# A pre-norm attention layer on eight cores: the normalized rows of each batch in a place of their own, Wo split earlier, projections on other slots

## The chip, the cores and the metric

The kernel runs on the 8 cores of one Trainium2 chip, each core on its own 2 of the 16 batch entries, with no exchange between cores. The time is device microseconds of the slowest core. Before the change three executions gave a median of 242.09 us (lowest 240.35).

## What is computed

```python
h = jnp.maximum(_layernorm(x, axis=-1), 0.0)
q = heads(h @ Wq + bq); k = heads(h @ Wk + bk); v = heads(h @ Wv + bv)
scores = jnp.einsum('bhqd,bhkd->bhqk', q, k) * scale
scores = jnp.where(adj[:, None] == 0, -jnp.inf, scores)
attn = jax.nn.softmax(scores, axis=-1)
out = jnp.einsum('bhqk,bhkd->bhqd', attn, v)
x = x + out.transpose(0, 2, 1, 3).reshape(b, s, D_MODEL) @ Wo + bo
```

x is 16 x 512 x 512 in float32, with 16 heads of 32; adj is an int32 mask of 16 x 512 x 512.

## The kernel before

Work is written by hand for each engine: every engine has one list of instructions that it goes through in order, and semaphores tie the lists together.

A core's 2 batches x 16 heads x 4 tiles of 128 query rows make 32 slots. A unit is one batch's group of four heads; unit u has the slots 4u to 4u+3, one for each tile. Batch 0 is units 0 to 3 (slots 0 to 15), batch 1 units 4 to 7. In slot n:

- TensorE makes the four heads' scores (`scores`, L786, 12 matmuls), transposes probabilities of slot n-1 for heads 2 and 3 (`transpose_probs`, L797) into two ring banks, then does what the tables give to this slot, then in even slots n >= 4 the product of probabilities and values (`values`, L826) for pair p = (n-4)/2, which is slots 2p and 2p+1. The scores of slot n+1 wait until VectorE has read all four scores of slot n.
- VectorE masks and takes the row maximum per head (L567), then transposes heads 0 and 1 in blocks of 32 x 32 (L585).
- ScalarE takes the exponentials (L457) and copies the ring banks out (L467).
- SP, after every odd slot, issues 16 transfers (L280) that put the 32 x 32 blocks of a pair where they belong for `values`. It issues all other loads and stores as well, in one order.

Matmuls are done in three parts of high and low halves: a value is rounded to its high half (`_hi`), and what is left is its low half (`_lo`). Both halves are in float32r.

`WORK_AT` says which projection TensorE makes in which slot into the work bank: q and k of a unit and v of a row tile (12 matmuls of 128x512 each), later the products with Wo: "o" for the four row tiles of batch 0, "p" for half the product of three tiles of batch 1. Slots 8, 9, 14, 23 and 26 have none. `SIDE_AT` gives what goes into the ring banks: v, "h" (the four transposes of one tile of batch 1's normalized rows) and "d" (the transposes of a unit's reciprocals). A ring bank is used again once its last content was copied out.

Batch 1's rows: VectorE makes statistics (`STATS_AT`), POOL the power for the standard deviation, VectorE applies them (`APPLY_AT`, L675), TensorE transposes (L722), ScalarE rounds to `h_hi` (L413), and VectorE subtracts for `h_lo` (L539). There is one `h_hi`, so ScalarE waits for batch 0's last projection k3 (slot 7) ahead of the first tile of batch 1.

After a unit: VectorE multiplies values by reciprocals (`scale_values`, L606), POOL adds the bias (L334), ScalarE rounds (L474), and POOL subtracts (L338). POOL does the last two steps of its own in one function, `attention_tail`, in slots 7, 11, ..., 31. In slots 20 to 23 POOL also splits the four chunks of Wo (L389, L391), and after each slot with a q or k projection it splits that (L349, L351). The first product with Wo, o0, is in slot 24 and waits for all four chunks; the wait for batch 0's attention is for the count of `attn_ready`.

SP loads batch 1's mask behind the blocks of pair 4 (slot 9), and Wo behind those of pair 7 (slot 15).

Of the kernel before, what the change touches and what calls it, by code (L numbers as in the profile page):

```python
# [5 lines left out]
ALU = mybir.AluOpType  # L6
ACT = mybir.ActivationFunctionType
F32 = mybir.dt.float32
F32R = mybir.dt.float32r
# [3 lines left out]
P = 128  # L13
# [11 lines left out]
T = 4  # L25
# [10 lines left out]
WORK_AT = {0: ("q", 1), 1: ("k", 1), 2: ("v", 2), 3: ("v", 3), 4: ("q", 2), 5: ("k", 2), 6: ("q", 3),  # L36
# [14 lines left out]

SIDE_AT = {2: [("v", 0)], 3: [("v", 1)], 8: [("h", 4), ("h", 5)], 9: [("h", 6), ("h", 7)]}
for _u in range(UNITS - 1):
# [16 lines left out]
VECTOR_COPIES = (0, 1)  # L70
OUTPUT_WEIGHTS_AT = {20: 0, 21: 1, 22: 2, 23: 3}
RESIDUAL_AT = {9: 0, 10: 1, 12: 2, 13: 3}
LAST_RESIDUAL_AT = {26: 0, 27: 1, 28: 2, 29: 3}
STATS_AT = {4: (0, 1), 5: (2, 3)}
APPLY_AT = {6: (0, 1), 7: (2, 3)}
WEIGHTS_HI = {"q": 2, "k": 3, "v": 4}
# [6 lines left out]
def build_kernel(nc, x, adj, Wq, bq, Wk, bk, Wv, bv, Wo, bo, out):  # L83
# [5 lines left out]
    with ExitStack() as ctx:  # L89
# [15 lines left out]
        K_HI, K_LO, Q_HI, Q_LO = range(4)  # L105
        h_hi = sb("h_hi", [P, C, S], F32R)
        h_lo = sb("h_lo", [P, C, S], F32R)
        v_sb = sb("v_sb", [P, B, T, D], F32)
# [10 lines left out]
        attn = sb("attn", [P, 2, S], F32)  # L119
        attn_hi = sb("attn_hi", [P, G, S], F32R)  # L120
        attn_lo = sb("attn_lo", [P, G, S], F32R)
        recip_t = sb("recip_t", [P, S], F32)
# [90 lines left out]
        def attn_parts(b):  # L213
            return (h_hi, h_lo) if b == B - 1 else (attn_hi, attn_lo)

# [24 lines left out]
        def _(sp):  # L240
# [29 lines left out]
            for n in range(BLOCK_SLOTS):  # L270
                if n == 16:
                    sp.wait_ge(mask_ready, 2 * T)
                    sp.dma_start(staged("o"), Wo.rearrange("(c p) n -> p c n", p=P)).then_inc(w_in["o"], DMA)
                if n % 2 == 1:
                    pair = n // 2
                    sp.wait_ge(blocks_ready, len(BLOCK_HEADS) * (n + 1))
                    wait(sp, value_done, pair - 1)
                    for quad in range(T):
                        for a in range(T):
                            sp.dma_start(  # L280
                                blocks_t[quad * DH:(quad + 1) * DH, pair % 2, a, :, :, :, :].rearrange(
                                    "p s y h i -> p (s y h i)"),
                                blocks[a * DH:(a + 1) * DH, pair % 2, quad, :, :, :, :].rearrange(
                                    "p s y h i -> p (s y h i)")).then_inc(blocks_in[pair % 2][quad], DMA)
                if n == 6:
                    sp.wait_ge(mask_ready, T)
                    load_residual(0)
                if n == 10:
                    sp.wait_ge(ring_full, ring_number(("h", 7)) + 1)
                    load_adj(1)  # L290
                if n == 24:
                    sp.wait_ge(w_split["o"], T)
                    load_residual(1)
# [6 lines left out]
        def _(pool):  # L300
# [28 lines left out]

            def attention_tail(u):  # L330

                g = u % G
                pool.wait_ge(attn_scaled, u + 1)
                pool.tensor_scalar(attn[:, u % 2, :], attn[:, u % 2, :], bias["v"][:, g:g + 1], None,  # L334
                                   ALU.add).then_inc(attn_biased, 1)
                pool.wait_ge(attn_hi_ready, u + 1)
                hi, lo = attn_parts(u // G)
                pool.tensor_tensor(lo[:, g, :], attn[:, u % 2, :], hi[:, g, :], ALU.subtract).then_inc(attn_ready, 1)  # L338
# [32 lines left out]
            for n in range(SLOTS):  # L371
                if n - 1 in WORK_AT:
                    work(WORK_AT[n - 1])
                if n == 6:

                    pool.wait_ge(ln_step, 2 * (2 * T + 1))
                    pool.tensor_tensor(rstd[:, :], var_eps[:, :], minus_half[:, :], ALU.pow).then_inc(rstd_ready, 1)
                if n >= T and n % T == 0:
                    spread_reciprocals(n // T - 1)
                if n >= 7 and n % T == 3:  # L380
                    attention_tail((n - 7) // T)
                if n in RESIDUAL_AT:
                    residual_bias(0, RESIDUAL_AT[n], res_in, res_ready)
                if n in OUTPUT_WEIGHTS_AT:

                    c = OUTPUT_WEIGHTS_AT[n]
                    pool.wait_ge(w_in["o"], DMA)
                    pool.wait_ge(work_full, WORK.index(("v", 7)) + 1)
                    pool.tensor_copy(w_hi["o"][:, c, :], staged("o")[:, c, :]).then_inc(output_hi_done, 1)  # L389
                    pool.wait_ge(output_hi_done, c + 1)  # L390
                    pool.tensor_tensor(w_lo["o"][:, c, :], staged("o")[:, c, :], w_hi["o"][:, c, :],  # L391
                                       ALU.subtract).then_inc(w_split["o"], 1)
                if n in LAST_RESIDUAL_AT:
                    residual_bias(1, LAST_RESIDUAL_AT[n], last_res_in, last_res_ready)
            work(WORK_AT[SLOTS - 1])

        @block.scalar
        def _(act):
# [12 lines left out]
            def rows_hi(nth, from_):  # L411
                cols = slice((nth % T) * P, (nth % T + 1) * P)
                act.activation(h_hi[:, :, cols], from_[:, :].rearrange("p (c n) -> p c n", c=C),  # L413
                               ACT.Relu).then_inc(h_hi_ready, 1)
# [13 lines left out]
            def side(item):  # L428
                kind, nth = item
                act.wait_ge(ring_full, ring_number(item) + 1)  # L430
                if kind == "v":
                    copy_v(nth, ring_bank_of(item))
                if kind == "h":

                    act.wait_ge(work_full, WORK.index(("k", 3)) + 1)
                    rows_hi(nth, ring_bank_of(item))
                if kind == "d":
                    copy_recip(nth)
# [31 lines left out]
            def attention_hi(u):  # L470
                if u == G:
                    act.wait_ge(work_full, WORK.index(("k", 7)) + 1)
                act.wait_ge(attn_biased, u + 1)
# [43 lines left out]
        def _(dve):  # L517
# [18 lines left out]
            def rows_lo(nth, from_):  # L536
                cols = slice((nth % T) * P, (nth % T + 1) * P)
                dve.wait_ge(h_hi_ready, nth + 1)
                dve.scalar_tensor_tensor(h_lo[:, :, cols], from_[:, :].rearrange("p (c n) -> p c n", c=C), 0.0,  # L539
                                         h_hi[:, :, cols], ALU.max, ALU.subtract).then_inc(h_split, 1)  # L540

# [101 lines left out]
            for n in range(SLOTS):  # L643
                maximum(n, 0)
                maximum(n, 1)
                for kind, nth in SIDE_AT.get(n, []):
                    if kind == "h":
                        rows_lo(nth, ring_bank_of((kind, nth)))
                maximum(n, 2)
                maximum(n, 3)  # L650
                if n == 0:
# [41 lines left out]
        def _(pe):  # L693
# [8 lines left out]
            def product(item, to, part=None):  # L702
                kind, nth = item
                if kind in "qk":
                    cols = slice((nth % G) * P, (nth % G + 1) * P)
                    hi, lo = w_hi[kind], w_lo[kind]
                    return project(to, [pair for c in range(C) for pair in
                                        ((hi[:, c, cols], h_hi[:, c, :]), (hi[:, c, cols], h_lo[:, c, :]),
                                         (lo[:, c, cols], h_hi[:, c, :]))], part)
                cols = slice((nth % T) * P, (nth % T + 1) * P)  # L710
                if kind == "v":
                    w, (left, right) = "v", (h_hi, h_lo)
                else:
# [127 lines left out]
            def first_product(kind, to):  # L841
# [5 lines left out]
                for c in range(C):  # L847
                    pe.matmul(to[:, :], hi[:, c, 0:P], h_hi[:, c, :], start=(c == 0), stop=False)
                if kind == "q":
                    pe.wait_ge(h_split, T)  # L850
                for c in range(C):
                    pe.matmul(to[:, :], hi[:, c, 0:P], h_lo[:, c, :], start=False, stop=False)
                pe.wait_ge(w_split[kind], SPLITS[kind])
                for c in range(C):
                    mm = pe.matmul(to[:, :], lo[:, c, 0:P], h_hi[:, c, :], start=False, stop=(c == C - 1))
                mm.then_inc(work_full, 1)
# [89 lines left out]
```

## Time and profile before

| | |
|---|---|
| median of the runs | 242.09 us |
| the profiled execution | 242.86 us |
| its span on the slowest core (core 3) | 241.1 us |
| spans of the 8 cores | 236.9 to 241.1 us |
| TensorE busy | 211.5 us, 88% |
| VectorE busy | 157.4 us, 65% |
| ScalarE busy | 161.8 us, 67% |
| POOL busy | 89.0 us, 37% |
| DMA, share of 16 engines | 43.4% |

The span runs from the first to the last instruction of the core. Busy time of TensorE is that of matmuls whose ends are modelled; its granted clock (PEclk) is a share of full speed, 1.00 or 0.50 at any moment, and a mean over a stretch. SP's issuing instructions are not counted as busy anywhere. All rows are of core 3.

### The profile page before, as it was taken

To read this page: it belongs to the slowest core of one execution; us is meant where nothing else is said; L and a number is where in the kernel's file an instruction comes from. 1 tells how busy PE (TensorE), PEld (TensorE's weight loads), DVE (VectorE), ACT (ScalarE), POOL (GpSimd) and SP (SyncE) were. 2 spreads that over 40 slices of the span, in tenths; PEclk is the share of its full clock that TensorE was granted. 3 is DMA by queue.
4 is the path that set the end of the run, shared out by engine and by line. 5 is a ranking of instruction groups with operands and counts; after the bars stand their busy time and mean duration, and the time that the engine had idled before them with its cause. 6 is when DMAs were issued, how large, how long until landed. Compare 5 with 4: busy or idle time off the path is not lost.

```text
span 241.1 us, 5067 instructions; the slowest of 8 cores (236.9 to 241.1 us)
## 1 busy us (share of the span) xinstructions
PE 211.5 (88%) x1705; PEld 151.2 (63%) x1705; DVE 157.4 (65%) x391; ACT 161.8 (67%) x380; POOL 89.0 (37%) x88
## 2 busy tenths in 40 slices
PE   6779789899997749998899999999509999999994
PEld 6567457576765428675576777676306667676673
DVE  2794794627978866557987658584920679484624
ACT  2543877556888767593989787796840689596730
POOL 2353333004342270337203053399361142682240
PEclk9959999999999997999799999999756999999999
DMA  6999203342147513484243468443346034360004
GB/s 143 341 229 281 97 1 82 97 108 69 44 108 195 143 38 84 117 205 113 53 105 89 105 194 162 103 103 94 85 108 183 36 93 106 90 220 24 0 3 174
DMA packets 17682, 27.88 MB, mean 116 GB/s; under 512 B 4204, under 2 KB 4216, under 8 KB 17656
## 3 DMA queue, kind: packets, MB, share of 16 engines
q1 hardware_dynamic: 17656, 27.55, 43.4%
q8 instruction: 14, 0.23, 0.4%
q14 instruction: 12, 0.10, 0.1%
HBM read 10.75 MB, written 2.10 MB: 53 GB/s over the span
## 4 chain that ended last, share of the span: by engine, by line
PE 64%; ACT 9%; DVE 7%; issue 5%; POOL 2%; DVEq 0%; ACTq 0%; POOLq 0%
PE work L699 24%; PE ring L797 12%; PE value L826 11%; PE score L786 10%; ACT probs L457 5%; DVE probs L567 3%; PE ring L699 2%; ACT probs_t L467 2%; PE ring L759 2%; DVE blocks L585 1%; PE score L834 1%; PE score L837 1%; PE score L835 1%; POOL attn L334 1%; DVE h_lo L539 1%
## 5 line engine op out<-in xcount | busy, mean ns | idle before, releaser
L567 DVE CUSTOM_DVE_ANT_0 probs<-score,mask_q 128x512 f32<-128x512 f32 x128 | 80.7, 685 | 48.3 <-PE score L786 45.5
L457 ACT ACTIVATE probs<-probs,top 128x512 f32<-128x512 f32 x128 | 91.8, 722 | 9.0 <-DVE top L567 9.0
L467 ACT COPY probs_t<-ring 128x512 f32<-128x512 f32 x64 | 37.1, 581 | 32.2 <-PE ring L797 32.2
L797 PE MATMUL ring<-identf,probs 128*128 128x128 f32 x288 | 42.5, 290 | 1.0 <-ACT probs L457 0.6
L797 PEld LDWEIGHTS ring<-identf,probs 128*128 128x128 f32 x288 | 32.5, 146 | 15.8 <-ACT probs L457 8.1
L786 PE MATMUL score<-qk 32*128 32x512 f32 x384 | 31.8, 433 | 9.8 <-DVE top L567 9.8
L585 DVE STREAM_TRANSPOSE blocks<-probs 128x512 f32<-128x512 f32 x56 | 36.7, 689 | 0.6 <-ACT probs L457 0.5
L826 PE MATMUL value<-blocks_t,v_sb 128*32 128x256 f32 x256 | 31.5, 389 | 0.0
L826 PE MATMUL value<-probs_t,v_sb 128*32 128x256 f32 x256 | 31.4, 389 | 0.0
L786 PEld LDWEIGHTS score<-qk 32*128 32x128 f32 x384 | 16.1, 184 | 22.5 <-issue 11.3
L457 ACT ACTIVATION_READ_ACCUMULATOR probs<-probs,top 128x1 f32 x128 | 24.6, 192 | 0.0
L334 POOL TENSOR_SCALAR attn<-attn,bias_all 128x512 f32<-128x512 f32 x7 | 11.0, 1566 | 31.2 <-DVE attn L606 31.2
L826 PEld LDWEIGHTS value<-blocks_t,v_sb 128*32 128x32 f32 x256 | 13.7, 111 | 12.8 <-issue 4.7
L349 POOL CAST qk<-full 128x512 fp32r<-128x512 f32 x14 | 8.6, 611 | 29.1 <-ACT full L450 29.1
L351 POOL TENSOR_TENSOR qk<-full,qk 128x512 fp32r<-128x512 f32 x14 | 18.1, 1294 | 1.1
L826 PEld LDWEIGHTS value<-probs_t,v_sb 128*32 128x32 f32 x256 | 13.7, 111 | 0.0
L699 PE MATMUL work<-wv_hi,attn_hi 128*128 128x512 f32 x16 | 7.7, 478 | 6.2 <-POOL wv_lo L391 6.2
L699 PE MATMUL work<-wv_hi,h_hi 128*128 128x512 f32 x30 | 12.4, 413 | 0.8 <-ACT v_sb L422 0.8
L338 POOL TENSOR_TENSOR attn_lo<-attn,attn_hi 128x512 fp32r<-128x512 f32 x4 | 5.1, 1280 | 19.1 <-ACT attn_hi L474 19.1
L699 PE MATMUL work<-wv_hi,h_lo 128*128 128x512 f32 x30 | 11.8, 392 | 0.0
L699 PE MATMUL work<-wv_lo,h_hi 128*128 128x512 f32 x30 | 11.8, 392 | 0.0
L699 PE MATMUL work<-h_hi,wq_hi 128*128 128x512 f32 x28 | 11.7, 419 | 0.0
(127 smaller groups left out, 352.7 us busy)
## 6 DMA issues: line engine op xcount, KB each, us to landing
blocks_t<-blocks SPq DMA_DIRECT2D x224, 64.0 KB, 2.0
x_sb<-in_x_dram SPq DMA_DIRECT2D x12, 256.0 KB, 4.7
probs<-in_L_gnn_Wq_dram SPq DMA_DIRECT2D x2, 512.0 KB, 7.2
probs<-in_L_gnn_Wk_dram SPq DMA_DIRECT2D x1, 1024.0 KB, 11.1
res<-in_adj_dram SPq DMA_DIRECT2D x4, 256.0 KB, 9.7
probs_t<-in_L_gnn_Wv_dram SPq DMA_DIRECT2D x1, 1024.0 KB, 14.7
res<-in_x_dram SPq DMA_DIRECT2D x4, 256.0 KB, 4.1
x_sb<-in_adj_dram SPq DMA_DIRECT2D x4, 256.0 KB, 3.7
```

The source lines that it names most:

```text
L334: pool.tensor_scalar(attn[:, u % 2, :], attn[:, u % 2, :], bias["v"][:, g:g + 1], None, ALU.add).then_inc(attn_biased, 1)
L338: pool.tensor_tensor(lo[:, g, :], attn[:, u % 2, :], hi[:, g, :], ALU.subtract).then_inc(attn_ready, 1)
L349: pool.tensor_copy(qk[:, nth % QK_SLOTS, hi, :], kept(item)).then_inc(qk_hi_ready, 1)
L351: pool.tensor_tensor(qk[:, nth % QK_SLOTS, lo, :], kept(item), qk[:, nth % QK_SLOTS, hi, :], ALU.subtract).then_inc(qk_split, 1)
L457: act.activation(probs[:, n % 2, j, :], probs[:, n % 2, j, :], ACT.Exp, bias=top[:, n, j:j + 1], scale=-1.0, accum_out=sums[:, n, j:j + 1] ...
L467: act.copy(probs_t[:, (n // 2) % 2, j - 2, :, (n % 2) * P:(n % 2 + 1) * P], ring_bank_of(item)[:, :].rearrange("p (c n) -> p c n", c=T)).t ...
L567: dve.tensor_tensor_reduce(probs[:, n % 2, j, :], score_bank[j][:, :], mask_q[:, n % T, :], -SCALE, POS_MAX, ALU.add, ALU.min, top[:, n, j ...
L585: dve.transpose(blocks[:, n // 2 % 2, :, n % 2, :, j, :].rearrange("p x y i -> p y x i"), probs[:, n % 2, j, :].rearrange("p (y x i) -> p ...
L699: mm = pe.matmul(to[:, :], lhs, rhs, start=(n == 0), stop=(n == len(pairs) - 1))
L786: mm = pe.matmul(score_bank[j][:, :], qk[head, u % QK_SLOTS, a, rows], qk[head, u % QK_SLOTS, b, :], start=(i == 0), stop=(i == 2))
L797: mm = pe.transpose(to[:, c * P:(c + 1) * P], probs[:, n % 2, j, c * P:(c + 1) * P], identf[:, :])
L826: mm = pe.matmul(value_bank[DH * j:DH * (j + 1), cols], v_sb[:, u // G, c, h * DH:(h + 1) * DH], transposed(pair, j, c), start=(c == 0), s ...
```

## The change

- `h_hi` and `h_lo` become one pair for each batch. `attn_hi` and `attn_lo` are gone: the attention of a batch is written over that batch's rows once its last k projection has run. So batch 1's rows no longer wait for batch 0's projections.
- Batch 1's four row tiles, two at a time in slots 8 and 9 before, go one at a time to slots 5, 6, 7 and 8; statistics go to slots 2 and 3, applications to 4 and 5. VectorE's step for a tile stands behind all four maxima of the slot instead of between them.
- The slots without a projection are now 8, 12, 18, 22 and 26.
- POOL splits Wo in slots 18 to 21, and `attention_tail` is two functions: the bias stays where it was, the subtraction goes to the end of the next slot's list (8, 12, ..., 28, and the end of the program).
- SP loads batch 1's mask ahead of the blocks of pair 4, and Wo ahead of those of pair 7.

```diff
-           7: ("k", 3), 10: ("q", 4), 11: ("k", 4), 12: ("v", 4), 13: ("v", 5), 15: ("v", 6), 16: ("v", 7),
-           17: ("q", 5), 18: ("k", 5), 19: ("q", 6), 20: ("k", 6), 21: ("q", 7), 22: ("k", 7), 24: ("o", 0),
+           7: ("k", 3), 9: ("q", 4), 10: ("k", 4), 11: ("v", 4), 13: ("v", 5), 14: ("v", 6), 15: ("v", 7),
+           16: ("q", 5), 17: ("k", 5), 19: ("q", 6), 20: ("k", 6), 21: ("q", 7), 23: ("k", 7), 24: ("o", 0),
...
-SIDE_AT = {2: [("v", 0)], 3: [("v", 1)], 8: [("h", 4), ("h", 5)], 9: [("h", 6), ("h", 7)]}
+SIDE_AT = {2: [("v", 0)], 3: [("v", 1)], 5: [("h", 4)], 6: [("h", 5)], 7: [("h", 6)], 8: [("h", 7)]}
...
-OUTPUT_WEIGHTS_AT = {20: 0, 21: 1, 22: 2, 23: 3}
+OUTPUT_WEIGHTS_AT = {18: 0, 19: 1, 20: 2, 21: 3}
...
-STATS_AT = {4: (0, 1), 5: (2, 3)}
-APPLY_AT = {6: (0, 1), 7: (2, 3)}
+STATS_AT = {2: (0, 1), 3: (2, 3)}
+APPLY_AT = {4: (0, 1), 5: (2, 3)}
...
-        h_hi = sb("h_hi", [P, C, S], F32R)
-        h_lo = sb("h_lo", [P, C, S], F32R)
+        h_hi = [sb(f"h{b}_hi", [P, C, S], F32R) for b in range(B)]
+        h_lo = [sb(f"h{b}_lo", [P, C, S], F32R) for b in range(B)]
...
-            return (h_hi, h_lo) if b == B - 1 else (attn_hi, attn_lo)
+            return h_hi[b], h_lo[b]
...
             for n in range(BLOCK_SLOTS):
-                if n == 16:
+                if n == 9:
+                    sp.wait_ge(ring_full, ring_number(("h", 7)) + 1)
+                    load_adj(1)
+                if n == 15:
                     sp.wait_ge(mask_ready, 2 * T)
                     sp.dma_start(staged("o"), Wo.rearrange("(c p) n -> p c n", p=P)).then_inc(w_in["o"], DMA)
...
-                if n == 10:
-                    sp.wait_ge(ring_full, ring_number(("h", 7)) + 1)
-                    load_adj(1)
...
-            def attention_tail(u):
-
+            def attention_bias(u):
                 g = u % G
                 pool.wait_ge(attn_scaled, u + 1)
                 pool.tensor_scalar(attn[:, u % 2, :], attn[:, u % 2, :], bias["v"][:, g:g + 1], None,
                                    ALU.add).then_inc(attn_biased, 1)
+
+            def attention_lo(u):
+
+                g = u % G
                 pool.wait_ge(attn_hi_ready, u + 1)
...
-                if n == 6:
+                if n == 4:
...
                 if n >= 7 and n % T == 3:
-                    attention_tail((n - 7) // T)
+                    attention_bias((n - 7) // T)
...
+                if n >= 8 and n % T == 0:
+                    attention_lo((n - 8) // T)
...
             work(WORK_AT[SLOTS - 1])
+            attention_lo(UNITS - 2)
...
-
-                    act.wait_ge(work_full, WORK.index(("k", 3)) + 1)
                     rows_hi(nth, ring_bank_of(item))
...
-                if u == G:
-                    act.wait_ge(work_full, WORK.index(("k", 7)) + 1)
+                if u % G == 0:
+
+                    act.wait_ge(work_full, WORK.index(("k", u + G - 1)) + 1)
...
+                maximum(n, 2)
+                maximum(n, 3)
                 for kind, nth in SIDE_AT.get(n, []):
                     if kind == "h":
                         rows_lo(nth, ring_bank_of((kind, nth)))
-                maximum(n, 2)
-                maximum(n, 3)
```

SP's list from the first blocks on (each pair has 16 block transfers; the three loads between them are the residual of batch 0 into `res`, the mask of batch 1 into `x_sb`, then Wo into `x_sb`), the lines of before with - and those of the change with +:

```order
-L280 DMA blocks_t<-blocks 32x512 x48
+L283 DMA blocks_t<-blocks 32x512 x48
 L247 DMA res<-in_x_dram 128x512 x4
-L280 DMA blocks_t<-blocks 32x512 x32
+L283 DMA blocks_t<-blocks 32x512 x16
 L243 DMA x_sb<-in_adj_dram 128x512 x4
-L280 DMA blocks_t<-blocks 32x512 x48
-L273 DMA x_sb<-in_L_gnn_Wo_dram 128x4x512
-L280 DMA blocks_t<-blocks 32x512 x64
+L283 DMA blocks_t<-blocks 32x512 x48
+L276 DMA x_sb<-in_L_gnn_Wo_dram 128x4x512
+L283 DMA blocks_t<-blocks 32x512 x80
```

The mask and Wo each stand one pair of blocks (16 transfers) further ahead.

POOL's list of before from k7's split (the first two rows) to the first two sums for batch 0's output (the last row), slots 23 to 26; `wv_hi` and `wv_lo` hold Wo here, and `h_lo` the low half of unit 4's attention:

```order
L349 CAST qk<-full 128x512
L351 TENSOR_TENSOR qk<-full,qk 128x512
L334 TENSOR_SCALAR attn<-attn,bias_all 128x512
L338 TENSOR_TENSOR h_lo<-attn,h_hi 128x512
L389 CAST wv_hi<-x_sb 128x512
L391 TENSOR_TENSOR wv_lo<-x_sb,wv_hi 128x512
L327 COPY recip_wide<-recip 128x512
L356 TENSOR_TENSOR res<-full,res 128x512 x2
```

And of the change, from Wo's last chunk in slot 21 (the next two rows split q7, the two behind the bias k7):

```order
L392 CAST wv_hi<-x_sb 128x512
L394 TENSOR_TENSOR wv_lo<-x_sb,wv_hi 128x512
L352 CAST qk<-full 128x512
L354 TENSOR_TENSOR qk<-full,qk 128x512
L333 TENSOR_SCALAR attn<-attn,bias_all 128x512
L352 CAST qk<-full 128x512
L354 TENSOR_TENSOR qk<-full,qk 128x512
L327 COPY recip_wide<-recip 128x512
L341 TENSOR_TENSOR h_lo<-attn,h_hi 128x512
L359 TENSOR_TENSOR res<-full,res 128x512 x2
```

Wo's last chunk no longer stands behind the subtraction of unit 4's attention, and that subtraction now stands behind the spread of the reciprocals (`recip_wide`).

VectorE's list at the end of slot 7 of before, from the last maximum (`top`) on to the first maximum of slot 8:

```order
L567 ISA top 128x1
L606 TENSOR_TENSOR attn<-value,recip_t 128x512
L585 STREAM_TRANSPOSE blocks<-probs 128x4x4x32 x2
L675 TENSOR_SCALAR x_sb<-x_sb,moments,rstd 128x512 x2
L567 ISA probs,top<-score,mask_q 128x512
```

And of the change, the same place:

```order
L572 ISA top 128x1
L544 SCALAR_TENSOR_TENSOR h_lo<-ring,h_hi 128x4x128
L611 TENSOR_TENSOR attn<-value,recip_t 128x512
L590 STREAM_TRANSPOSE blocks<-probs 128x4x4x32 x2
L572 ISA probs,top<-score,mask_q 128x512
```

A tile's low half came in ahead of the block transposes, and the applications left from behind them.

## Rows read from the trace of the kernel before

**Rows 1.** Stretches: length, busy us (count) of each engine, PEclk, DMA share, GB/s.

```profile
57.91:74.26 16.35, 16.35 (x137) 11.95 (x134) 13.57 (x38) 12.60 (x31) 6.59 (x8) 1.00 0.28 70
74.26:89.15 14.89, 8.49 (x90) 5.31 (x90) 10.81 (x28) 11.09 (x28) 7.38 (x7) 1.00 0.51 138
89.15:102.40 13.25, 13.25 (x101) 9.67 (x102) 8.56 (x22) 9.03 (x24) 2.19 (x3) 0.87 0.36 90
102.40:121.30 18.90, 17.45 (x153) 11.33 (x152) 14.87 (x36) 14.64 (x39) 7.48 (x7) 0.91 0.50 123
121.30:167.08 45.78, 45.78 (x396) 32.78 (x393) 31.84 (x86) 38.01 (x93) 21.14 (x22) 1.00 0.50 122
167.08:170.90 3.82, 2.00 (x24) 1.38 (x21) 2.67 (x9) 2.22 (x5) 2.42 (x3) 1.00 0.37 91
170.90:187.27 16.37, 10.19 (x65) 6.83 (x65) 5.57 (x14) 6.68 (x18) 6.29 (x6) 0.58 0.49 132
191.94:196.69 4.75, 4.42 (x58) 2.71 (x57) 3.82 (x11) 4.44 (x14) 2.54 (x2) 1.00 0.33 83
```

**Rows 2.** Chain that ended last: start us, us, what (slots 20, 22, 24, 28, 29).

```profile
148.94 0.91 PE score L786 x12
149.85 1.02 PE ring L797 x8
150.87 2.75 PE work L699 x12
153.62 1.86 PE value L826 x32
...
164.85 0.44 PE ring L759 x4
...
171.46 1.56 POOL attn L334
...
178.91 1.27 POOL wv_lo L391
180.22 5.26 PE work L699 x12
...
206.14 1.86 PE value L826 x32
...
209.03 0.90 PE score L786 x8
```

**Rows 3.** SP's timeline: start us, us, instruction, count; then the page's DMA issues (KB, us to landing).

```profile
62.83 9.78 SPq L280 DMA_DIRECT2D blocks_t<-blocks  x16
...
100.65 2.00 SPq L243 DMA_DIRECT2D x_sb<-in_adj_dram  x4
...
138.13 0.57 SPq L273 DMA_DIRECT2D x_sb<-in_L_gnn_Wo_dram  x1
138.79 32.36 SPq L280 DMA_DIRECT2D blocks_t<-blocks  x48
...
blocks_t<-blocks SPq DMA_DIRECT2D x224, 64.0 KB, 2.0
```

**Rows 4.** Timelines of VectorE, TensorE and ScalarE, slots 7, 8 and 12 (idle before, releaser).

```profile
73.77 1.29 DVE L585 STREAM_TRANSPOSE blocks<-probs 128x512 f32<-128x512 f32 x2
...
76.59 0.63 PE L722 MATMUL ring<-identf,x_sb 128*128 128x128 f32 x4 [0.33 <-ACT probs_t L467]
...
79.42 1.29 DVE L539 SCALAR_TENSOR_TENSOR h_lo<-ring,h_hi 128x512 fp32r<-128x512 f32 x2 [1.94 <-ACT h_hi L413]
...
82.07 0.60 ACT L474 CAST attn_hi<-attn 128x512 fp32r<-128x512 f32 x1
...
109.71 1.55 DVE L550 TENSOR_SCALAR mask_q<-x_sb 128x512 bf16<-128x512 int32 x1 [3.63 <-DMA x_sb<-in_adj_dram]
```

**Rows 5.** POOL's timeline in slots 28 and 29.

```profile
206.75 1.28 POOL L338 TENSOR_TENSOR h_lo<-attn,h_hi 128x512 fp32r<-128x512 f32 x1 [4.12 <-ACT h_hi L474]
...
210.46 0.61 POOL L327 COPY recip_wide<-recip 128x512 f32<-128x512 f32 x1
```

More of the change, by code:

```diff
@@ L119, in build_kernel @@
         attn = sb("attn", [P, 2, S], F32)
-        attn_hi = sb("attn_hi", [P, G, S], F32R)
-        attn_lo = sb("attn_lo", [P, G, S], F32R)
         recip_t = sb("recip_t", [P, S], F32)
@@ L412, in rows_hi @@
                 cols = slice((nth % T) * P, (nth % T + 1) * P)
-                act.activation(h_hi[:, :, cols], from_[:, :].rearrange("p (c n) -> p c n", c=C),
+                act.activation(h_hi[nth // T][:, :, cols], from_[:, :].rearrange("p (c n) -> p c n", c=C),
                                ACT.Relu).then_inc(h_hi_ready, 1)
@@ L538, in rows_lo @@
                 dve.wait_ge(h_hi_ready, nth + 1)
-                dve.scalar_tensor_tensor(h_lo[:, :, cols], from_[:, :].rearrange("p (c n) -> p c n", c=C), 0.0,
-                                         h_hi[:, :, cols], ALU.max, ALU.subtract).then_inc(h_split, 1)
+                dve.scalar_tensor_tensor(h_lo[nth // T][:, :, cols], from_[:, :].rearrange("p (c n) -> p c n", c=C),
+                                         0.0, h_hi[nth // T][:, :, cols], ALU.max, ALU.subtract).then_inc(h_split, 1)
             def qk_lo(kind, u, from_):
@@ L706, in product @@
                     hi, lo = w_hi[kind], w_lo[kind]
+                    high, low = h_hi[nth // G], h_lo[nth // G]
                     return project(to, [pair for c in range(C) for pair in
-                                        ((hi[:, c, cols], h_hi[:, c, :]), (hi[:, c, cols], h_lo[:, c, :]),
-                                         (lo[:, c, cols], h_hi[:, c, :]))], part)
+                                        ((hi[:, c, cols], high[:, c, :]), (hi[:, c, cols], low[:, c, :]),
+                                         (lo[:, c, cols], high[:, c, :]))], part)
                 cols = slice((nth % T) * P, (nth % T + 1) * P)
                 if kind == "v":
-                    w, (left, right) = "v", (h_hi, h_lo)
+                    w, (left, right) = "v", (h_hi[nth // T], h_lo[nth // T])
                 else:
@@ L847, in first_product @@
                 for c in range(C):
-                    pe.matmul(to[:, :], hi[:, c, 0:P], h_hi[:, c, :], start=(c == 0), stop=False)
+                    pe.matmul(to[:, :], hi[:, c, 0:P], h_hi[0][:, c, :], start=(c == 0), stop=False)
                 if kind == "q":
@@ L851, in first_product @@
                 for c in range(C):
-                    pe.matmul(to[:, :], hi[:, c, 0:P], h_lo[:, c, :], start=False, stop=False)
+                    pe.matmul(to[:, :], hi[:, c, 0:P], h_lo[0][:, c, :], start=False, stop=False)
                 pe.wait_ge(w_split[kind], SPLITS[kind])
                 for c in range(C):
-                    mm = pe.matmul(to[:, :], lo[:, c, 0:P], h_hi[:, c, :], start=False, stop=(c == C - 1))
+                    mm = pe.matmul(to[:, :], lo[:, c, 0:P], h_hi[0][:, c, :], start=False, stop=(c == C - 1))
                 mm.then_inc(work_full, 1)
```

## The prediction

> **What bounds the kernel now.** I read the stretches first, then the chain of waits, then SP's timeline. A slot at full clock is a run of TensorE pieces without a hole [rows 2]: scores 0.91 us, two transposes of probabilities 1.02, a projection of twelve matmuls 2.75, in even slots the values 1.86, and once per unit the reciprocals' transposes 0.44. So an odd slot with a projection is 4.68, an even one 6.54, with reciprocals 6.98. The stretches [rows 1] show where the slots are longer than this: slots 8 and 9 take 14.89 us with TensorE busy for 8.49, slots 12 to 14 take 18.90 at a granted clock of 0.91, and slot 24 takes 16.37 at 0.58, where the pieces make 6.54. Slots 15 to 22 (45.78) have no hole at all. Slot 23, with no projection, takes 3.82 with TensorE busy for 2.00: there VectorE's four maxima set the length.
>
> In slot 24 the chain [rows 2] tells why: POOL adds the bias to unit 4's attention at 171.46, then waits for ScalarE's rounding and subtracts, and only then splits the last chunk of Wo (178.91). TensorE's product with Wo starts at 180.22, and its twelve matmuls take 5.26 instead of 2.75: half clock (1.2 of 2.4 GHz), after TensorE has waited.
>
> SP is the second thing that is nearly full. Each pair of slots needs 16 block transfers, and 48 of them, issued without a break, took 32.36 us: 10.79 a pair [rows 3]. A pair of slots with two projections lasts 11.22. That is little room, and it is there only because the slots are long.
>
> **The change, part by part.** First TensorE alone, as if SP were free. Nothing is added to its work, so I redo the slot lengths.
>
> Slots 5 to 7 each get one row tile's four transposes: 0.44 (the shape of the reciprocals') and a wait for ScalarE's copy out of the same ring bank, 0.33 in the nearest row [rows 4], 0.85 with the start. 16.35 becomes 18.9 (+2.55). LayerNorm's statistics go to slots 2 and 3, where VectorE waits for TensorE anyway. Its applications go to slots 4 and 5: the next maximum can be late by about 1 us, which a 6.54 us slot covers; in a 3.85 us slot it would show in full.
>
> Slot 8 keeps one such tile and no projection: 0.91 + 1.02 + 0.85 + 1.86, about 4.7. VectorE now does its four maxima before it waits for the rounding of the tile, so the next scores are free in time; in before it waited 1.94 us between the maxima [rows 4]. Slot 9 is 4.68 with q4, plus a wait for ScalarE: in a comparable slot without projection ScalarE is busy 4.44 of 4.75 us [rows 1], and slot 8 adds a tile's rounding (about 0.5) and the attention's, 0.60 [rows 4], 5.5 in all against 4.7. I take 0.8 (between 0 and 1.6). Slots 8 and 9: 10.2 for 14.89 (-4.7). Slots 10 and 11 lose the half clock that followed the hole: 11.66 for 13.25 (-1.6).
>
> Slots 12 to 14: slot 12 has no projection, 3.85 as in slot 23 but with the values inside; slot 13 is 4.68 and 0.7 of the same ScalarE wait; slot 14 is full, 6.98. The wait of 3.63 for the second mask [rows 4] goes, as its load is now issued before pair 4's blocks. 16.2 for 18.90 (-2.7).
>
> Slots 15 to 22: the projections leave slots 18 and 22, which are even, where values and reciprocals fill what VectorE needs: 4.75, as slot 26 is now [rows 1]. Four odd slots of 4.68, two of 6.54 and two of 4.75 make 41.3 for 45.78 (-4.5). Slot 23 gets k7 (4.68), and slot 24 loses its wait: Wo's four chunks are split in POOL's slots 18 to 21, and the subtraction of unit 4's attention stands behind k7's split, so no projection of batch 0 is behind it. 11.22 for 20.19 (-9.0). If the clock did not recover it would be 2.5 less.
>
> One wait is added. The subtraction of unit 5's attention now stands behind POOL's spread of the reciprocals in slot 28. Before it ran at 206.75 and the spread at 210.46 [rows 5]; behind the spread's 0.61, and 0.3 earlier since other steps went ahead, it starts near 210.8, takes 1.28 and ends near 212.1. p0 in slot 29 waits for it, and could start two pieces after the scores of 209.03 [rows 2], near 211. Queued behind p0 are the transposes of slot 29. I take +0.9 (0 to 1.3).
>
> TensorE alone: 2.55 - 4.7 - 1.6 - 2.7 - 4.5 - 9.0 = -20.0. The profiled execution took 242.86 us, 1.8 more than its span of 241.1 (the median of the runs is 242.09). 242.86 - 20.0 + 0.9 = **223.8**.
>
> Now SP. The bytes and the 224 block transfers stay, but pair 3's now start when slot 7's block transposes end: 75.06 in before [rows 4], 1.7 later for two longer slots and 1.4 for the tile's VectorE step in front (0.65, and the wait for ScalarE), so 78.2. From there to the landing of pair 12, whose values run in slot 28, SP has ten pairs (10 x 10.79 = 107.9), the second mask 2.00, Wo 0.57 [rows 3], the second residual (four loads like the mask's, 2.0), about 0.2 of gaps and 2.0 for the last landing [rows 3]. 78.2 + 107.9 + 4.8 + 2.0 = 192.9. TensorE alone would come to these values 20.0 earlier than the 206.14 of before [rows 2], at 186.1. So SP is late by 6.8 us there. It is late from pair 4 on: the mask's four loads now stand ahead of its blocks, which end at 78.2 + 10.8 + 2.1 + 10.8 + 2.0 = 103.9, while slot 12, free of a projection, wants them near 100.5. Later pairs find SP busy, because pairs of slots with a free slot last 9.4 us, less than 10.79. After slot 28 only one more pair is needed, in slot 30, and its landing (about 203.8) meets TensorE there near 205.
>
> The price of a pair is bounded by rows: 9.78 for the fastest [rows 3] gives 10 us less and SP is hidden; 11.0 gives 2 us more. I take 10.79, as it is from pairs in a row, which is the state to come. Sum: 242.86 - 20.0 + 6.8 + 0.9 = **230.5**.
>
> What a DMA costs its issuer is 0.67 us in that row (32.36 / 48), against 2.0 from issue to landing [rows 3]. The Trainium skill ("DMA: Bandwidth & Descriptors", Issuing engines are not separate DMA queues) calls the sequencer's time to initiate a DMA usually small relative to the DMA itself; by that SP costs nothing and the sum is 223.8. Its page "Perfetto Trace Analysis" (What "DMA-bound" means) names a solid issuing track as a bound of its own, as SP's is from 138.79 to 171.15; by that it is 230.5.
>
> **Rivals.**
> (a) SP stays hidden: 223.8. For it: single pairs at 9.78, and no values of before ever waited for blocks. Against: 10.79 over three pairs in a row. It needs pairs under 10.1.
> (b) More waits than counted: TensorE's wait for pair 4's blocks, about 3.4 us, lowers the clock as the hole before slot 10 did (slots 10 and 11: 0.87, 1.6 us lost), and a second wait or a late pair 3 adds 2 to 3 us that nothing covers. A late pair 3 moves everything behind it one for one. 235.
> (c) The change does not remove slot 24's wait: Wo, whose load stands behind SP's late pair 6, comes late for POOL's slot 18, and the four splits (about 2 us each) slip behind attention's steps again. Then some 9 us return: 239.5. Against: Wo is issued near 124, by the count above in slot 16, two slots before its first split and eight before its use.
> (d) Slower than before: repeated short waits for blocks, one per pair, keep the clock at half. In slots 12 to 27 TensorE has 83 us of work at full clock. 16.4 us must be lost to reach 247 from 230.5, and the 6.8 of SP's lateness covers as much first, so 23 us of that work would have to run at half clock, 46 us long. For it: 13.7 us at half in slot 24 (16.37 at 0.58). Against: slot 23 idles for 1.8 us of its 3.82 and is still at 1.00 [rows 1], and the waits to come are mostly shorter.
>
> **How the numbers follow.** SP-bound as worked out 0.60, by its own price 227 to 234; (a) 0.22; (b) 0.12; (c) 0.04; (d) 0.02. The prediction is 230.5. The range 223 to 237 holds (a), the first and (b). A measurement here tells about 2%, so faster means under 237.2: all of the first and (a), 0.11 of (b), 0.93 in all; within 2% the rest of (b) and (c), 0.05; slower 0.02.
>
> **What will show it.** Slot 24 without TensorE's wait for POOL's wv_lo, at a clock near 1. SP's blocks back to back from pair 3 (near 78) to pair 12. TensorE's values waiting for blocks in slot 12, by some 3 us, and in slots 22, 26 and 28 by about 1; if they wait for nothing, (a) holds. Slots 5 to 7 0.85 longer each. p0 in slot 29 waiting for POOL's h_lo. I am wrong if pair 3 starts after 81, if a hole of over 2 us stands elsewhere, or if the end is not set by SP though it is above 226.

## The result, and the profile after

Before, the median was 241.25 us over four runs (240.35 to 242.09, and one of 510.56); after, it is **232.6 us** (231.92 to 233.15). The ratio is 0.9637, with a 95% interval of 0.9601 to 0.9674: 3.6% faster. The forecast was 230.5, or 4.8% under 242.09. The profiled execution took 233.15 us; its span on the slowest core is 231.4, and 225.3 on the fastest. In what follows the ratios are of executions in the chip's usual, faster state alone, while the medians are of all executions and lie up to 0.4 us above those of the fast ones (`e_half_issues`: 225.65, and 225.29 for the fast ones). The rows below are of the slowest core, core 2. The line numbers of the changed kernel are a few higher than before.

The page of the changed kernel, busy time, TensorE's granted clock and the chain that ended last:

```profile
PE 203.9 (88%) x1705; PEld 145.6 (63%) x1705; DVE 155.9 (67%) x391; ACT 161.2 (70%) x380; POOL 89.7 (39%) x88
...
PEclk9999999999999999999999999999999997999999
...
SPq 37%; PE 27%; issue 9%; ACT 7%; DMA 3%; DVE 2%; POOL 2%; POOLq 0%; ACTq 0%; DVEq 0%
```

SP's issuing now has the largest share of the chain, and the clock dips in one place only.

The stretches, with the columns of [rows 1]. They are slots 5 to 7, 8 and 9, 10 and 11, 12 to 14, 15 to 22, 23, 24, 28, and 29:

```profile
57.80:77.02 19.22, 18.23 (x150) 13.19 (x146) 13.52 (x34) 14.52 (x35) 5.54 (x6) 1.00 0.29 69
77.02:86.94 9.92, 9.33 (x91) 6.19 (x90) 9.20 (x25) 8.98 (x24) 6.57 (x6) 1.00 0.59 168
86.94:98.60 11.66, 11.66 (x101) 8.44 (x100) 7.62 (x21) 9.32 (x24) 5.38 (x6) 1.00 0.61 170
98.60:116.82 18.22, 15.53 (x153) 10.94 (x153) 13.70 (x36) 14.91 (x39) 5.63 (x5) 1.00 0.41 100
116.82:160.62 43.80, 40.80 (x372) 28.69 (x369) 31.95 (x85) 35.88 (x89) 23.52 (x24) 1.00 0.49 119
160.62:165.31 4.69, 4.69 (x36) 3.50 (x32) 3.54 (x10) 3.69 (x12) 0.31 (x1) 1.00 0.32 76
165.31:172.42 7.11, 6.61 (x66) 4.63 (x66) 4.78 (x13) 6.26 (x17) 3.54 (x4) 1.00 0.43 104
187.13:198.43 11.30, 9.28 (x74) 5.95 (x74) 3.67 (x11) 6.16 (x17) 5.25 (x4) 0.85 0.41 100
198.43:203.96 5.53, 4.45 (x35) 3.33 (x34) 3.98 (x12) 3.94 (x11) 4.35 (x5) 1.00 0.41 100
```

Slot 24 takes 7.11 where [rows 1] has 16.37. Slots 8 to 11 take 21.58 for 28.14. Longer than TensorE's pieces make them are above all slots 12 to 14, 15 to 22, 28 and 29; slot 24 still has a wait of 0.5.

What TensorE waited for in the changed kernel (us in total, times, longest):

```profile
PE value L832 <- DMA blocks_t<-blocks: 7.0, 4, 2.7
...
PE work L704 <- POOL h_lo L341: 1.1, 1, 1.1
```

POOL's `wv_lo`, for which slot 24 waited in [rows 2], is gone from this list. The block transfers, which no values of before waited for, lead it. SP's timeline says why (start, us, instruction, count):

```profile
78.52 10.01 SPq L283 DMA_DIRECT2D blocks_t<-blocks  x16
88.57 2.03 SPq L243 DMA_DIRECT2D x_sb<-in_adj_dram  x4
90.70 32.03 SPq L283 DMA_DIRECT2D blocks_t<-blocks  x48
122.78 0.64 SPq L276 DMA_DIRECT2D x_sb<-in_L_gnn_Wo_dram  x1
123.52 55.51 SPq L283 DMA_DIRECT2D blocks_t<-blocks  x80
179.07 2.04 SPq L247 DMA_DIRECT2D x_sb<-in_x_dram  x4
181.21 21.98 SPq L283 DMA_DIRECT2D blocks_t<-blocks  x32
```

From pair 3 at 78.52 SP issues without a break worth naming until pair 13 is out at 203.19. Pair 12's last issue ends half way through the last row, at 192.16, and TensorE's values for it start at 193.90.

### The profile page after: what moved, and what is told of

Its sections match the earlier page's. It is cut to its first block, busy times and chain, and to the rows that moved or that the text cites. A ratio compares the mean times of both kernels' runs of the same rounds, so it can differ in the third digit from the quotient of the medians.

```text
span 231.4 us, 5064 instructions; the slowest of 8 cores (225.3 to 231.4 us)
## 1 busy us (share of the span) xinstructions
PE 203.9 (88%) x1705; PEld 145.6 (63%) x1705; DVE 155.9 (67%) x391; ACT 161.2 (70%) x380; POOL 89.7 (39%) x88
## 2 busy tenths in 40 slices
DMA packets 17682, 27.88 MB, mean 120 GB/s; under 512 B 4204, under 2 KB 4216, under 8 KB 17656
## 4 chain that ended last, share of the span: by engine, by line
SPq 37%; PE 27%; issue 9%; ACT 7%; DMA 3%; DVE 2%; POOL 2%; POOLq 0%; ACTq 0%; DVEq 0%
SPq L283 35%; PE work L704 9%; PE ring L803 4%; ACT probs L461 4%; PE score L792 4%; PE value L832 3%; DMA x_sb<-in_x_dram 3%; PE ring L704 3%; ACT probs_t L471 3%; PE score L840 1%; PE ring L728 1%; PE score L843 1%; PE score L841 1%; SPq L243 1%; SPq L247 1%
## 5 line engine op out<-in xcount | busy, mean ns | idle before, releaser
L803 PE MATMUL ring<-identf,probs 128*128 128x128 f32 x288 | 40.1, 280 | 0.9 <-ACT probs L461 0.6
L803 PEld LDWEIGHTS ring<-identf,probs 128*128 128x128 f32 x288 | 30.9, 141 | 15.1 <-issue 8.7
L832 PE MATMUL value<-probs_t,v_sb 128*32 128x256 f32 x256 | 32.4, 397 | 0.0
L832 PEld LDWEIGHTS value<-blocks_t,v_sb 128*32 128x32 f32 x256 | 15.1, 113 | 20.1 <-issue 11.6
L792 PEld LDWEIGHTS score<-qk 32*128 32x128 f32 x384 | 16.0, 183 | 16.2 <-issue 10.7
L704 PE MATMUL work<-wv_hi,h_hi 128*128 128x512 f32 x46 | 19.0, 413 | 1.9 <-POOL h_lo L341 1.1
L704 PE MATMUL work<-wv_hi,h_lo 128*128 128x512 f32 x46 | 18.1, 392 | 0.0
L704 PE MATMUL work<-wv_lo,h_hi 128*128 128x512 f32 x46 | 18.0, 391 | 0.0
L327 POOL COPY recip_wide<-recip 128x512 f32<-128x512 f32 x7 | 4.4, 633 | 28.1 <-DVE recip L605 28.0
L580 DVE COPY blocks_t<-ring 128x512 f32<-128x512 f32 x8 | 5.3, 687 | 11.7 <-PE ring L803 11.7
L704 PE MATMUL work<-h_hi,wk_hi 128*128 128x512 f32 x28 | 11.5, 412 | 0.0
```

Source lines behind the costliest of these rows:

```text
L704: mm = pe.matmul(to[:, :], lhs, rhs, start=(n == 0), stop=(n == len(pairs) - 1))
L792: mm = pe.matmul(score_bank[j][:, :], qk[head, u % QK_SLOTS, a, rows], qk[head, u % QK_SLOTS, b, :], start=(i == 0), stop=(i == 2))
L803: mm = pe.transpose(to[:, c * P:(c + 1) * P], probs[:, n % 2, j, c * P:(c + 1) * P], identf[:, :])
L832: mm = pe.matmul(value_bank[DH * j:DH * (j + 1), cols], v_sb[:, u // G, c, h * DH:(h + 1) * DH], transposed(pair, j, c), start=(c == 0), s ...
```

## The experiments

All ran against the kernel before on the same chip, whose medians there were 241.31 to 242.12; ratios are to it. Edits are to the changed kernel unless it is said that they are to the kernel before.

### Which part carries the gain

**Wo split late again** (e_wo_late). The rest of the change stays; Wo's chunks and attention's subtraction go back to their old places.

```diff
-OUTPUT_WEIGHTS_AT = {18: 0, 19: 1, 20: 2, 21: 3}
+OUTPUT_WEIGHTS_AT = {20: 0, 21: 1, 22: 2, 23: 3}
...
+                    attention_lo((n - 7) // T)
...
-                if n >= 8 and n % T == 0:
-                    attention_lo((n - 8) // T)
```

> The changed kernel with Wo's part undone on POOL: splits in slots 20 to 23, and the attention's two steps together as before. Slot 24 waits again, some 9.3 us more than now. My theory: in that time SP catches up, the waits for blocks in slots 26 and 28 (about 3.5 us with the half clock behind them) and p0's wait go, so it costs 4.5 to 5.5, 237 to 238 us. Rival, the waits are independent of each other: 232.6 + 9.3 = 242.

237.67 us, ratio 0.9808 (0.9746 to 0.9869). TensorE's waits in it:

```profile
PE work L702 <- POOL wv_lo L395: 6.6, 1, 6.6
...
PE value L830 <- DMA blocks_t<-blocks: 3.0, 1, 3.0
```

Slot 24 is 15.88 us again, at a granted clock of 0.68:

```profile
165.90:181.78 15.88, 9.29 (x66) 6.06 (x66) 4.70 (x13) 6.39 (x17) 7.86 (x8) 0.68 0.50 134
```

With TensorE held up there, SP catches up: slots 26 and 28 wait for no block.

**Wo's part alone** (e_wo_alone), put into the kernel before:

```diff
-OUTPUT_WEIGHTS_AT = {20: 0, 21: 1, 22: 2, 23: 3}
+OUTPUT_WEIGHTS_AT = {18: 0, 19: 1, 20: 2, 21: 3}
...
-                if n == 16:
+                if n == 15:
...
+                if n >= 8 and n % T == 0:
+                    attention_lo((n - 8) // T)
...
```

> The kernel before, with only Wo's part of the change: Wo's load one pair of blocks earlier, its four splits in POOL's slots 18 to 21, and the subtraction of a unit's attention behind the spread in the next slot. Rows, statistics, projections and the mask's load stay where they were. If SP's list of block transfers takes what the other parts give (my theory), this part alone gives nearly all: slot 24 falls from 16.4 to about 6.6 us, p0 waits 0.9, pair 12's blocks land near 197 just when the values want them, 234 to 235 us. If the parts simply add up and the whole change's gain of 8.6 us is shared in proportion to the -9.0 of -20.0 that the prediction gave to slots 23 and 24, it gives half of it, 237 to 238.

234.72 us, ratio 0.9675 (0.9615 to 0.9734). This one part gives 7.4 of the some 9 us. The three others together add 2.1 by the medians, which are of different chips, and 0.9 by the ratios (0.9675 and 0.9637, whose intervals overlap), though slots 5 to 22 alone are 6.35 us shorter (109.17 in the first five of [rows 1], 102.82 after).

### What SP's issuing costs

**Half as many block transfers, each twice as large** (e_half_issues). This kernel leaves out the move of blocks to other partitions, so its attention is not the reference's, and only its time is read:

```diff
-                        for a in range(T):
+                        for a in range(0, T, 2):
...
-                                blocks[a * DH:(a + 1) * DH, pair % 2, quad, :, :, :, :].rearrange(
-                                    "p s y h i -> p (s y h i)")).then_inc(blocks_in[pair % 2][quad], DMA)
+                                blocks[quad * DH:(quad + 1) * DH, pair % 2, a:a + 2, :, :, :, :].rearrange(
+                                    "p a s y h i -> p (a s y h i)")).then_inc(blocks_in[pair % 2][quad], DMA)
...
```

> The changed kernel with 8 transfers of 32 x 1024 for a pair instead of 16 of 32 x 512: the same bytes into the same tile, but blocks stay on their own partitions, so the attention's values are not the reference's. SP's issues are halved, 5.4 us a pair. My theory: TensorE alone sets the time, as summed in the prediction, 223.8, between 223 and 226. Rival, the DMA engines or the bytes set it: 231 to 233, no change against the changed kernel.

225.65 us, ratio 0.9307 (0.9248 to 0.9365). Its stretches, slots 5 to 7, 8 and 9, 10 and 11, 12 to 14, 15 to 22, 23 with 24, and 28:

```profile
58.79:78.01 19.22, 18.23 (x148) 13.19 (x145) 13.53 (x34) 14.53 (x35) 5.55 (x6) 1.00 0.43 111
78.01:87.92 9.91, 9.33 (x90) 6.20 (x90) 9.19 (x25) 8.97 (x24) 6.58 (x6) 1.00 0.65 163
87.92:99.58 11.66, 11.66 (x101) 8.44 (x100) 7.62 (x21) 9.33 (x24) 5.39 (x6) 1.00 0.52 133
99.58:115.97 16.39, 15.74 (x154) 10.71 (x153) 13.94 (x36) 14.82 (x39) 5.84 (x5) 1.00 0.59 130
115.97:157.29 41.32, 40.66 (x374) 28.32 (x370) 31.62 (x85) 35.29 (x88) 23.55 (x24) 1.00 0.51 121
157.29:168.50 11.21, 11.21 (x100) 7.92 (x96) 8.39 (x23) 10.57 (x27) 4.94 (x5) 1.00 0.52 118
...
182.62:190.19 7.57, 7.57 (x75) 5.30 (x74) 3.67 (x11) 6.17 (x17) 3.78 (x3) 1.00 0.60 133
```

The bytes are the same (27.86 MB against 27.88), and no value waits for a block. SP's issues of one pair:

```profile
79.50 5.06 SPq L283 DMA_DIRECT2D blocks_t<-blocks  x8
```

That is 0.63 us for a transfer of 128 KB, against 10.01 / 16 = 0.63 for one of 64 KB. So the price is one of issues, not of bytes; the mask's four loads of 256 KB in the changed kernel's timeline, 2.03 us for all, cost no more each.

**A quarter of the issues moved to POOL** (e_pool_quad):

```diff
-                    for quad in range(T):
+                    for quad in range(T - 1):
...
+            def last_quad(pair):
+                pool.wait_ge(blocks_ready, len(BLOCK_HEADS) * (2 * pair + 2))
+                wait(pool, value_done, pair - 1)
+                for a in range(T):
+                    pool.dma_start(
...
```

> The changed kernel with 4 of each pair's 16 block transfers (those into the last 32 partitions) issued by POOL; the other loads stay with SP. A pair costs SP 12 x 0.67 = 8.1 us and POOL about 4 x 0.55 = 2.2. My theory, SP's issue time is the bound: TensorE alone sets the time, as with half the issues, 224.5 to 227 us. Rival, seen in the run with loads on POOL: transfers of a second issuer get between and land late, so most of the wait stays, 229 to 232.

224.76 us, ratio 0.9318 (0.9288 to 0.9348). Pair 3 in its SP and POOL timelines:

```profile
80.13 7.31 SPq L283 DMA_DIRECT2D blocks_t<-blocks  x12
...
82.45 2.03 POOL L378 DMA_DIRECT2D blocks_t<-blocks  x4
```

SP's pair is 7.31 us, and slots 15 to 22 take 41.32 as above. The rest of the transfers, the bytes and the waits in the program are those of the changed kernel: 232.6 - 224.8 = 7.8 us is what SP's issuing cost it.

**The same in the kernel before** (e_before_quad), to see whether SP cost anything there:

> The kernel before with 4 of each pair's 16 block transfers issued by POOL. My theory: before the change SP's issues cost little, as TensorE's own waits leave them room; only the mask's load, behind pair 4, lands some 2.5 us earlier and takes up to 3 us of the wait in slots 12 to 14 on the cores that have it. 239.5 to 242 against 241.3. Rival, SP's issues always cost what they cost in the changed kernel (8 us): 233.

241.18 us, ratio 0.9983 (0.9944 to 1.0021): nothing. SP became a bound only when TensorE got faster.

**Wo's part and POOL's quarter in the kernel before** (e_wo_quad), to price the three other parts with SP out of the way:

> The kernel before with Wo's part of the change alone and with 4 of 16 block transfers issued by POOL. With SP free the prediction's slot lengths give 242.9 - 9.8 (slot 24) - 2.9 (slots 13 and 14 without the mask's wait) + 0.9 (p0) = 231.1: 230 to 232. If so, the rows, the projections' new slots and the mask's place are worth 5 to 7 us more with SP free (224.8 with all parts), but only 2 with SP as it is (234.7 against 232.6).

234.51 us, ratio 0.9731 (0.9673 to 0.979); that expectation missed by about 3 us. Its stretches (slots 8 and 9, 10 and 11, 23, 24) show where:

```profile
73.82:89.47 15.65, 9.92 (x89) 5.88 (x88) 11.30 (x28) 11.11 (x27) 8.30 (x10) 0.87 0.34 99
89.47:103.92 14.45, 14.45 (x100) 10.55 (x100) 8.57 (x22) 9.04 (x24) 5.49 (x8) 0.79 0.52 145
165.68:169.50 3.82, 2.00 (x24) 1.38 (x21) 2.67 (x9) 2.22 (x5) 2.40 (x4) 1.00 0.44 107
169.50:177.80 8.30, 8.23 (x64) 5.83 (x64) 5.50 (x14) 6.68 (x18) 6.29 (x8) 0.79 0.41 102
```

Slot 24 waits for nothing of POOL's, but its clock is at half for a part of it, behind the hole of slot 23. I had taken slots 8 to 11 as they were before (28.14, here 30.10) and slot 24 at full clock (6.54, here 8.30). So the four medians stand like this:

| | blocks issued by SP | a quarter by POOL |
|---|---|---|
| before | 241 to 242 | 241.18 |
| before with Wo's part | 234.72 | 234.51 |
| the whole change | 232.6 | 224.76 |

By these medians the other three parts are worth 234.51 - 224.76 = 9.75 us if SP is free, and 2.1 if it is not (10.0 and 0.9 by the ratios).

### What stands in SP's queue, and in which order

**Mask, Wo and second residual issued by POOL** (e_loads_pool), which takes some 4.7 us of issues from SP:

```diff
+                if n == 9:
+                    pool.wait_ge(ring_full, ring_number(("h", 7)) + 1)
+                    for t in range(T):
+                        pool.dma_start(adj_sb(1)[:, t, :], adj[1, t * P:(t + 1) * P, :]).then_inc(adj2_in, DMA)
...
```

> The changed kernel with three loads issued by POOL instead of SP: batch 1's mask (slot 9), Wo (slot 16) and batch 1's residual (slot 22), 4.6 us of SP's issues behind pair 3. My theory: pair 12 lands 4.6 us earlier, and the half clock behind that wait may go with it: 226.5 to 228 us. Rival, it is not SP's issue time but what the transfers take on the DMA engines: no change, 232 to 233. A second rival: POOL loses so much by issuing them that its splits come late: above 233.

230.52 us, ratio 0.9526 (0.9469 to 0.9583): 2.1 less than the changed kernel, where 4.6 or more were expected. POOL's mask load and, on TensorE, the values of pair 3 in slot 10:

```profile
84.55 2.39 POOL L369 DMA_DIRECT2D x_sb<-in_adj_dram  x4
...
94.26 0.64 PE L834 MATMUL value<-blocks_t,v_sb 128*32 128x256 f32 x2 [3.17 <-DMA blocks_t<-blocks]
```

SP had issued pair 3 from 77.52 to 88.86, so its last blocks took over 5 us to land, against 2.0 in [rows 3]. The mask's megabyte went out in between. A slot that never waited now waits 3.17 us and runs its values at half clock (0.64 a row, where they take 0.41 in slot 12). SP then has to wait itself for the blocks of slots 10 and 11: it issues nothing from 100.16 to 102.96, which gives back 2.8 of the 4.7 us. Being in SP's queue had kept this load behind the blocks. That the load delayed the blocks is read from their times alone; no run moved the load elsewhere.

**Mask behind pair 4, Wo behind pair 7** (e_sp_order), the old order with the rest of the change:

```diff
-                if n == 9:
-                    sp.wait_ge(ring_full, ring_number(("h", 7)) + 1)
-                    load_adj(1)
...
+                if n == 10:
+                    sp.wait_ge(ring_full, ring_number(("h", 7)) + 1)
+                    load_adj(1)
...
```

> The changed kernel with SP's old order: batch 1's mask behind pair 4's blocks and Wo behind pair 7's. The number of issues is the same. Simplest form of my theory, only the sum of SP's issues counts: no change, 232 to 233. What I expect, from the wait of 3.63 us for the mask in the kernel before: pair 4 lands 2 us earlier, but VectorE waits for the mask in slot 12 until about 109 and its block transposes stand behind that, so SP idles some 4 us before pair 6 and everything behind is later: 235.5 to 237.

234.89 us, ratio 0.973 (0.9702 to 0.9758). If only the sum of SP's issues counted, this would have been the changed kernel's time; it is 2.3 above it, and 0.6 under the 235.5 that were expected at least. VectorE, which holds the scores' release:

```profile
110.29 0.43 DVE L555 TENSOR_SCALAR mask_q<-x_sb 128x512 bf16<-128x512 int32 x1 [5.06 <-DMA x_sb<-in_adj_dram]
```

The mask's load goes out at 103.10, behind pair 4, and VectorE wants it at 105.2: the wait of 3.63 in [rows 4] comes back as 5.06. TensorE then waits 3.1 us for the maxima in front of slot 14, which starts at half clock and takes 9.80 us. SP stands idle for 1.4 us ahead of pair 6 and 3.2 ahead of pair 7.

### The tail, the best version, and a repeat

**Attention's subtraction ahead of the spread in slot 28 only** (e_lo_first):

```diff
+                if n == 28:
+                    attention_lo(5)
...
```

> The changed kernel with the subtraction of unit 5's attention ahead of the spread of the reciprocals in POOL's slot 28. My theory: p0 in slot 29 no longer waits 1.1 us, and behind pair 12 nothing covers it: 231.5 to 232, 0.9 to 1.1 us less. Rival: slot 29's length is set by ScalarE's exponentials, no change.

231.23 us, ratio 0.9574 (0.9545 to 0.9603). Slot 29 is 4.72 us instead of 5.53, and the wait for POOL's `h_lo` is gone.

**Together** (e_best): POOL's quarter, this order, and ScalarE's rounding of attention behind its last exponential in slots 8 and 12.

> The changed kernel with POOL issuing 4 of 16 block transfers, unit 5's subtraction ahead of the spread in slot 28, and ScalarE's rounding of a unit's attention behind the last exponential in slots 8 and 12. From the run with half the issues (225.6): 1.0 less for p0, about 1.2 less for slots 9 and 13, where the scores' transposes waited for ScalarE: 223 to 224.5 us. If POOL's transfers land late: 228 to 230.

**223.29 us**, ratio 0.9252 (0.923 to 0.9275): 9.3 us below the changed kernel. Its chain that ended last:

```profile
PE 76%; ACT 8%; issue 2%; DVE 0%; ACTq 0%
```

**The changed kernel again on another chip** (after_again):

> The changed kernel as it is, beside the two others: 231.5 to 233.5, and TensorE's longest waits for blocks in slots 12 and 28.

232.77 us, ratio 0.9645 (0.958 to 0.971). Its profiled execution was the fastest of five, 230.56 us; the longest waits of its slowest core, core 0, are in slot 12 (3.62) and slot 28 (2.26).

## Why the prediction came out as it did

**Its mechanism held; the time came out 2.1 us above it by the median, 2.65 by the profiled execution.** Step by step:

*TensorE alone.* The forecast lengths and those with SP out of the way (`e_half_issues`) are: slots 5 to 7, 18.9 and 19.22; 8 and 9, 10.2 and 9.91; 10 and 11, 11.66 and 11.66; 12 to 14, 16.2 and 16.39; 15 to 22, 41.3 and 41.32; 23 and 24, 11.22 and 11.21. No term is off by more than 0.35 us. The sum said 223.8; the two kernels without SP's bound took 225.65 and 224.76. The profiled execution of the first took 225.14, 1.3 above the sum, and 0.9 of that is ahead of slot 5: its core began that slot at 58.79, against 57.91 before.

*Wo's part.* Slots 23 and 24 were to give 9.0 us of the 20.0. They gave 20.19 - 11.80 = 8.4, and undoing Wo's part (`e_wo_late`) brought slot 24 back to 15.88. Rival (c) falls.

*SP.* Pair 3 was to start at 78.2 and started at 78.52. Pair 12 was to land at 192.9, and its values started at 193.90: 1.0 late, of which 0.3 was there at the start. The price of 10.79 a pair held on average (10.9), though single pairs took 10.01 to 12.45. Rival (a) falls by the waits of 7.0 us, and by the 7.8 us that POOL's quarter gave back. The waits named ahead came: in slot 12 (2.7, of "some 3"), in slot 28 (2.0, of "about 1"), and in 22 and 26, which took 5.35 and 5.34 us, some 0.6 over the 4.75 of the forecast. (In these two the profile names ScalarE's copy as what came last, but the blocks landed only 0.14 us ahead of the values in both, at 158.62 and 180.44, and in `e_half_issues` the values of slot 22 start 0.48 us before that copy ends.) Slot 18 was not named, and took 6.62 instead of 4.75.

*The step that was mis-sized, in the profiled execution: the wait in slot 28 was counted as a wait alone.* TensorE at the values of pair 12:

```profile
193.90 0.64 PE L832 MATMUL value<-blocks_t,v_sb 128*32 128x256 f32 x2 [2.02 <-DMA blocks_t<-blocks]
```

The rows that follow are at half clock, and these values take 3.57 us (193.90 to 197.47) instead of the 1.86 of [rows 2]: 1.7 us that the sum left out, with nothing behind it to take them up. Rival (b) names this mechanism, but put it behind pair 4's wait in slot 12. On core 2 that wait cost no clock at all; on the seven others, with waits of 2.55 to 3.69 us, the values of slot 12 did run at half clock. Core 2 and core 1:

```profile
103.29 0.41 PE L832 MATMUL value<-blocks_t,v_sb 128*32 128x256 f32 x2 [2.69 <-DMA blocks_t<-blocks]
...
103.58 0.64 PE L832 MATMUL value<-blocks_t,v_sb 128*32 128x256 f32 x2 [2.68 <-DMA blocks_t<-blocks]
```

On those seven cores SP later stood idle for 0.6 to 1.4 us between Wo's load and pair 7, where core 2 shows 0.1. So (b)'s mechanism was there on most cores, but the time stayed 2.4 us under its 235. Rival (d), half clock all along, falls: the mean granted clock is 0.970 to 0.993 on the eight cores, 0.993 on this one. With 1.0 for the landing and 1.7 for the clock, 230.5 becomes 233.2; the profiled execution took 233.15. Without the half clock in slot 28 it would have been no faster than core 7, whose span is 230.1 against 231.4, so 1.3 of the 1.7 reach the time. In the profiled execution of `after_again` no core ran slot 28's values at half clock, and it took 230.56. That this one agrees with 230.5 is in part luck: the medians on both chips are some 2 us higher, and no trace shows what the other executions met. The gain is 8.8 us of 242.09 (by the ratio) instead of 11.6.

*One core stood for eight.* The forecast followed one core, and the time is that of the slowest. Pair 12's values start between 189.50 (core 3) and 194.24 (core 7) on the eight cores, and only core 2 ran them at half clock; its slot 29 ended last, at 203.96. A forecast of such a wait has to be that of the worst core.

*p0 in slot 29.* It was to wait 0.9 longer; slot 29 is 5.53 where its pieces make 4.72. POOL's rows are those the step worked out (spread, then subtraction, then p0's first matmul):

```profile
199.61 0.61 POOL L327 COPY recip_wide<-recip 128x512 f32<-128x512 f32 x1 [7.23 <-DVE recip L605]
200.18 1.27 POOL L341 TENSOR_TENSOR h_lo<-attn,h_hi 128x512 fp32r<-128x512 f32 x1
...
201.50 0.50 PE L704 MATMUL work<-wv_hi,h_hi 128*128 128x512 f32 x1 [1.08 <-POOL h_lo L341]
```

`e_lo_first` gave back 1.4 us by the medians, with the wait gone.

*The two rules.* The kernel before and the changed one give opposite answers on what an issue costs: nothing in the one (`e_before_quad`), 7.8 us in the other. The Trainium skill's sentence that initiating a DMA is usually small beside the DMA ("DMA: Bandwidth & Descriptors", Issuing engines are not separate DMA queues) would have given 223.8, and the trace does not bear it out after the change: an issue takes 0.63 us where the landing takes 2.0, and the issues cost 7.8 us. The Trainium skill's reading of a solid issuing track as a bound of its own ("Perfetto Trace Analysis", What "DMA-bound" means) agrees with SP's rows from 78.52 to 203.19.

What stays open: why some single issues of the 16 last 1 to 2 us instead of 0.6, which makes one pair 10.01 us and another 12.45. No run tested it.

## What to carry to other kernels

Before you shorten the busiest engine, add up what each issuing queue needs per step of the loop and set it beside the new length of that step: here 16 issues at 0.63 to 0.67 us met steps of 9.4 to 11.2 us, and three of four parts of the change were worth 1 to 2 us until a quarter of the issues moved to another engine, POOL, and some 10 after. Price a new wait of TensorE with the half clock that may follow it, on the slowest of the cores. A load that shares a queue with urgent transfers is kept behind those ahead of it, so look at what it would run beside before you move it.

## What the runs showed of the hardware that I had not expected

- The price of a block transfer on SP did not depend on its size: 0.63 us at 64 KB and at 128 KB. POOL's four took 2.03 us, 0.51 each.
- The length of a wait did not tell whether half clock follows: 2.69 us in slot 12 left the values at 0.41 us a row, 2.02 us in slot 28 put them at 0.64, both on core 2 in one execution; 2.68 in slot 12 of core 1 put them at 0.64, too.
- A load of 1 MB went with late landings of the 64 KB transfers near it, whichever engine issued it. Issued by POOL in the midst of pair 3 (`e_loads_pool`), the pair's last issue landed over 5 us later, where 2.0 is the median. Issued by SP ahead of pair 7 (Wo, in the changed kernel), the pair's first transfer took 7.1 us to land, and its last 2.0 again.
- The mask's step on VectorE (128x512 int32 to bf16) took 0.43 and 0.99 us in `e_sp_order` and 1.55 in [rows 4]; no run tested why.
